# Eleven passes of a four-stage pipeline: four of them in a loop on the engines, or all written out

## The diff under test

`iterations` calls the body eleven times with the pass as a constant; the loop on the engines is gone, and with it the register arithmetic for the waits of passes 4 to 7. In all eleven passes the increments of `passed` are gone (in `normalise` and `keep_x1` on GpSimd, in `stats` and `top16` on VectorE, in `router_T` on TensorE). The operations on data, their order, the tiles and the values waited for are the same.

```diff
-        passed = one("passed")
...
-        def iterations(eng, body):
-
-
-            for i in range(DEPTH):
-                body(i, range(i + 1))
-            with eng.Fori(DEPTH, PAIRS) as i:
-                body(i, range(DEPTH))
-            for i in range(PAIRS, PAIRS + DEPTH - 1):
-                body(i, range(i - PAIRS + 1, DEPTH))
+        def iterations(body):
+
+
+            for i in range(PAIRS + DEPTH - 1):
+                body(i, range(max(i - PAIRS + 1, 0), min(i + 1, DEPTH)))
...
-            iterations(sp, body)
+            iterations(body)
...
                 pool.wait_ge(mv_ok, after(pair, 1))
-                pool.sem_inc(passed, 1)
                 g.tensor_scalar(ln[:, 0, :], mv[:, :, 1], eps, None, ALU.add).then_inc(ln_ok, 1)
...
                 pool.wait_ge(ln_ok, after(pair, 4))
-                pool.sem_inc(passed, 1)
                 for b in range(2):
...
                 dve.wait_ge(S_ok, after(pair, 8, 4 * b + c + 1))
-                dve.sem_inc(passed, 1)
                 for h in hs:
                     v.max(top[:, b, h, 0:8], S[:, b, h, :]).then_inc(max1_ok, 1)
                 for h in hs:
                     dve.wait_ge(max1_ok, after(pair, 2 * NH, b * NH + h + 1))
-                    dve.sem_inc(passed, 1)
                     v.match_replace(S1[:, h % 4, :], top[:, b, h, 0:8], S[:, b, h, :], GONE).then_inc(rep1_ok, 1)
                 for h in hs:
                     dve.wait_ge(rep1_ok, after(pair, 2 * NH, b * NH + h + 1))
-                    dve.sem_inc(passed, 1)
                     v.max(top[:, b, h, 8:16], S1[:, h % 4, :]).then_inc(max2_ok, 1)
                 for h in hs:
                     dve.wait_ge(max2_ok, after(pair, 2 * NH, b * NH + h + 1))
-                    dve.sem_inc(passed, 1)
                     v.match_replace(Sb[:, h, :], top[:, b, h, 8:16], S1[:, h % 4, :], GONE).then_inc(rep2_ok, 1)
...
                     pe.wait_ge(rlT_ok, after(i, 2, b + 1))
-                    pe.sem_inc(passed, 1)
                     r = back_to(half(1, b, L, NE), rlT[:, b, :])
```

More of the change, by code:

```diff
@@ L570, in body @@
                     shift(i2, 0, 3)
-            iterations(pool, body)
+            iterations(body)
         @block.vector
@@ L848, in body @@
                     x_after_swiglu(i3)
-            iterations(dve, body)
+            iterations(body)
         @block.scalar
@@ L1213, in body @@
                     exps(i2, 0, 2)
-            iterations(act, body)
+            iterations(body)
         @block.tensor
@@ L1661, in body @@
                     turned(6, y3T, y3T_ok, i3).then_inc(pe_y3t, 1)
-            iterations(pe, body)
+            iterations(body)
 def kernel(**inputs):
```

## The computation

```python
# layer 0: attention to the context, three experts, gate
nx = layer_norm(x, gamma, beta)
ev = softmax((nx @ Wq) @ (ctx @ Wk).T * 128**-0.5) @ (ctx @ Wv)
combined = concat([nx, ev, cond])
probs = softmax(combined @ router_W + router_b)                    # 3 experts
h = silu(combined @ e_w1 + e_b1)                                   # per expert, 256 wide
routed = sum(probs * (h @ e_w2 + e_b2))
g = sigmoid(silu(combined @ gate_w1 + gate_b1) @ gate_w2 + gate_b2)
x = x + g * (routed @ out_w + out_b)
# layer 1: windowed self attention, top-16 cross attention, SwiGLU; each
# with layer norm, scale, shift and gate computed from cond
x = x + g_msa * window_attention(modulate(ln(x)), heads=16, window=64, shift=32)
scores = q @ k.T / sqrt(8)                                         # 16 heads, 128 x 120
top_s, top_i = top_k(scores, 16)
x = x + g_mca * ((softmax(top_s) @ v[top_i]) @ w_co + b_co)
u = modulate(ln(x)) @ w_m1 + b_m1
x = x + g_mlp * (silu(u[:512]) * u[512:] @ w_m2 + b_m2)
```

## Baseline

| | before |
|---|---|
| time, median of 3 runs | 534.13 us (533.85 to 535.26) |
| profiled execution | 532.33 us |
| its span | 530.3 us |
| granted clock of TensorE, mean | 0.939 |
| busy TensorE | 422.0 us (80%) |
| busy VectorE | 408.0 us (77%) |
| busy ScalarE | 339.2 us (64%) |
| busy GpSimd | 260.7 us (49%) |
| instructions of the profile | 13345 |

### Its profile

The page is one execution under the profiler, slowest core; times in us unless marked ns, Lnnn a source line. Parts: engine busy times, 40 slices in busy tenths (PEclk is TensorE's granted clock), DMA queues, the critical chain, the costliest instruction groups (busy, mean ns, idle before and its releaser), DMA issues. The chain is left out here.

```text
span 530.3 us, 13345 instructions
## 1 busy us (share of the span) xinstructions
PE 422.0 (80%) x3497; PEld 294.5 (56%) x3497; DVE 408.0 (77%) x2038; ACT 339.2 (64%) x798; POOL 260.7 (49%) x436
## 2 busy tenths in 40 slices
PE   2995498869899889888988889879998895666345
PEld 1783275537666766476656656665676554434234
DVE  3222154999899989798989898998999899498900
ACT  1252264747689768777877779767887683566333
POOL 5403013353748384637572767357546563537422
PEclk9996798989999999999999999999999997898568
DMA  8200001000100110011001000101010001000000
GB/s 220 103 1 22 11 18 29 9 21 24 30 10 23 32 30 11 22 30 29 8 22 31 11 25 21 34 1 33 21 36 11 7 21 36 20 2 21 0 2 10
DMA packets 21417, 13.88 MB, mean 26 GB/s; under 512 B 6228, under 2 KB 20874, under 8 KB 21354
## 3 DMA queue, kind: packets, MB, share of 16 engines
q1 hardware_dynamic: 18754, 9.81, 7.2%
q0 software_dynamic: 592, 2.03, 1.2%
q10 hardware_dynamic: 2008, 1.38, 1.0%
HBM read 6.06 MB, written 1.05 MB: 13 GB/s over the span
## 5 line engine op out<-in xcount | busy, mean ns | idle before, releaser
L479 POOL TENSOR_TENSOR E_<-S,top 128x480 f32<-128x480 f32 x64 | 63.8, 1002 | 75.0 <-DVE top L644 74.7
L498 POOL TENSOR_TENSOR P<-E_,rc 128x480 f32<-128x480 f32 x64 | 66.8, 1059 | 20.2 <-DVE E_ L663 13.2
L644 DVE MAX8 top<-S 128x8 f32<-128x120 f32 x256 | 53.4, 271 | 16.7 <-ACT S L962 16.4
L656 DVE MATCH_REPLACE8 Sb<-top,S 128x120 f32<-128x120 f32 x256 | 65.6, 268 | 0.0
L648 DVE MATCH_REPLACE8 S<-top,S 128x120 f32<-128x120 f32 x256 | 65.5, 267 | 0.0
L1223 PE MATMUL ps<-kbdc,qcT 128*128 128x480 f32 x128 | 61.2, 589 | 0.7 <-ACT qcT L1065 0.7
L652 DVE MAX8 top<-S 128x8 f32<-128x120 f32 x256 | 53.1, 270 | 0.0
L1226 PE MATMUL ps<-ident,P 128*120 128x128 f32 x256 | 42.0, 297 | 11.8 <-POOL P L498 11.3
L1226 PEld LDWEIGHTS ps<-ident,P 128*120 128x120 f32 x256 | 31.9, 149 | 27.3 <-issue 15.9
L1223 PE MATMUL ps<-kbd,q1T 128*64 128x512 f32 x128 | 35.6, 662 | 12.0 <-issue 11.9
L469 POOL TENSOR_TENSOR u<-u,sa 128x256 f32<-128x256 f32 x32 | 24.9, 779 | 40.2 <-ACT u L954 36.9
(11 more groups left out here) (207 smaller groups left out, 1045.8 us busy)
## 6 DMA issues: line engine op xcount, KB each, us to landing
kbd<-k1T SPq DMA_DIRECT2D x128, 8.0 KB
kbdc<-kcT SPq DMA_DIRECT2D x128, 7.5 KB
ew<-in_L_xcond_e_w ACTq DMA_DIRECT2D x1, 1152.0 KB
xM<-xA SPq DMA_DIRECT2D x8, 128.0 KB, 2.1
xB<-xM SPq DMA_DIRECT2D x8, 128.0 KB
c<-in_ctx SPq DMA_DIRECT2D x8, 120.0 KB, 2.1
vcM<-vcA SPq DMA_DIRECT2D x8, 120.0 KB, 2.8
vcB<-vcM SPq DMA_DIRECT2D x8, 120.0 KB, 2.5
```

The lines of the kernel that those rows point to most:

```text
L479: g.tensor_tensor(E_[:, h:h + 4, :], S[:, b, h:h + 4, :], top[:, b, h:h + 4, 0:1].to_broadcast([L, 4, LC]), ALU.subtract) \
L498: g.tensor_tensor(P[:, b, h:h + 4, :], E_[:, h:h + 4, :], rc[:, h:h + 4, None].to_broadcast([L, 4, LC]), ALU.mult).then_inc(P_ok, 1)
L644: v.max(top[:, b, h, 0:8], S[:, b, h, :]).then_inc(max1_ok, 1)
L656: v.match_replace(Sb[:, h, :], top[:, b, h, 8:16], S1[:, h % 4, :], GONE).then_inc(rep2_ok, 1)
```

## Timing with the edit

New time over old: 0.9693, so faster.

| | before | after |
|---|---|---|
| time, median of 4 runs each | 533.99 us (532.37 to 535.26) | 517.34 us (516.56 to 518.89) |
| profiled execution | 532.33 us | 518.89 us |
| its span | 530.3 us | 517.1 us |
| granted clock of TensorE, mean | 0.939 | 0.931 |
| busy TensorE / VectorE | 422.0 / 408.0 us | 416.8 / 404.8 us |

The ratio of the times is 0.9693 (95% interval 0.9659 to 0.9728): 16.6 us faster, more than twice the 7.5 us that were forecast.

The account below looks back on a forecast made before the run. VectorE was taken to set the pace. From 534.1 us, 7.7 us for jump gaps and 0.3 us for increments came off, giving 526.1; 0.5 us was given back: 526.6 us, range 523.8 to 529.6.

Parts of the forecast that it names:

- The engine that sets the pace: In the rewritten stretch VectorE sets the pace, working 46.51, 45.28 and 47.54 of 50 us; TensorE at most 46.13.
- The jump: At the loop's three backward jumps VectorE loses 7.7 us of issue gaps between 160 and 440 us; writing out removes them.
- no new gap in the written code: The already written stretch, 100 to 160 us, has no issue gap on VectorE, so none is expected in the new code.
- The increments: Removing them gains nothing in the selection, where other work covers the 0.25 us pitch, and 0.3 us in GpSimd's normalisation.
- Given back: Some gaps may return as longer waits for scores, as other engines lose catch-up time (TensorE's slack under 5 us): 0.5 us.
- The way to a slower time: Fetching run-once code could stall 2.66 us twice in each of four passes: 21.3 us lost, 547.7 us; slower had chance 0.03.

## Looking back

### Why the prediction was right in its first step and wrong in its size

The kernel became 16.6 us faster (533.99 to 517.34 us), where 7.5 us were forecast. The largest part, 7.9 us, is three backward jumps, each of which held VectorE, the engine that sets the pace, for 2.6 us. The prediction had this part. It missed what lies between VectorE's operations: 2.0 us of register arithmetic for the waits, for which it had no term, and 4.6 us of increments of the semaphore `passed`, which it put at 0.3 us.

**The engine that sets the pace: right.** The argument was that VectorE bounds the passes and that its idle time is what can be gained. It worked 45.0 to 47.5 us of 50 in the looped passes before and works 46.9 to 48.2 us after. But its idle time was not all that could be gained: registers and increments sat between operations and showed almost nowhere as a wait.

**The jump: right, and only half of the gain.** The prediction took 2.6 us for each of three backward jumps, 7.7 us, and expected no new gap in the written code. With the loop of four cut into two loops of two, one jump less made the kernel 2.4 us faster, two issue gaps were left of three, and the step between the passes without a jump fell from 54.9 to 52.2 us with the register waits still there. This is the largest part of the 16.6 us. The jump is long on VectorE alone. The sequencers' rows for the line of the loop, before the change, at the end of pass 4:

```profile
L260 POOLq COMPARE_BRANCH  x1: 45/45/45, 215.0 to 215.0; - x1
L260 POOLq MOVE  x1: 34/34/34, 215.3 to 215.3; - x1
L260 ACTq COMPARE_BRANCH  x1: 54/54/54, 217.6 to 217.6; - x1
L260 ACTq MOVE  x1: 29/29/29, 217.9 to 217.9; - x1
L260 PEldq COMPARE_BRANCH  x1: 238/238/238, 218.7 to 218.7; - x1
L260 PEldq FUSED_REGOPS  x1: 41/41/41, 219.0 to 219.0; - x1
L260 DVEq COMPARE_BRANCH  x1: 63/63/63, 219.4 to 219.4; - x1
L260 DVEq FUSED_REGOPS  x1: 74/74/74, 222.6 to 222.6; - x1
```

GpSimd, ScalarE and TensorE execute the next row 0.3 us behind the compare, VectorE 3.1 us behind it (2.9 and 3.0 us at the other two jumps).

**The register arithmetic: the prediction had no term for it.** The waits of the looped passes were computed in registers, 63 operations of that kind in VectorE's pass alone. A looped pass without a jump took 52.3 us, a written one with the same increments 51.8 us: 0.5 us a pass, 2 us in four. Four loops of one pass each, for which the build left entries and compares but no register waits, took 51.8 us a pass too, so this part is the registers' and not the loop's. It lies ahead of the first maxima of the selections (0.2 us a pass) and of one product behind them (0.19 us). It showed in the profile before: a looped pass took 54.9 us and the written pass ahead of it, from the router's maximum to the router's maximum, 51.8 us; the difference of 3.1 us is more than the gap of 2.6 us. The prediction read the gap alone and never compared the passes.

**The increments: sized at 0.3 us, worth 4.6 us.** With all passes written out and the increments kept, the kernel took 521.96 us, without them 517.34 us, and a pass 51.8 and 51.1 us. The prediction looked at the selection, where increments are the most frequent, and found them hidden under value loads and replacements. That step holds nearly: with the 832 of the selection put back alone the kernel took 516.9 us, but a pass took 51.3 us instead of 51.1, and the difference stands at the first maxima, behind the first increment of a selection, where no operation covers it. And the finding was carried over to all increments. Between two short operations that depend on each other nothing covers one: from VectorE's statistics to the aggregation it was 0.63 us with the increment and is 0.52 us without, four times a pass. Laid side by side, an undisturbed pass of VectorE with and without increments differs by 0.44 us at these four places, by 0.2 us at the first maxima of the selections, and by 0.04 us at one sum of the experts. VectorE's waits before, from 160 to 440 us, had named the place, in a line that the prediction did not use (0.8 us in five waits, the longest 0.2 us):

```profile
DVE mv L635 <- DVE st L631: 0.8, 5, 0.2
```

With the increments of the statistics put back alone a pass took 51.3 to 51.8 us, and with the 64 of GpSimd's normalisation alone 51.3 us. The single times of these two kernels (522.0 and 520.7 us) are less sharp than their passes, since their runs spread by 3.3 to 3.8 us; taken at their word, the two would come to 8.1 us, more than all increments together.

What the increment costs is the place of the wait. In the trace an increment and the wait ahead of it are one instruction of the sequencer; without the increment the operation on data holds the wait itself. Written out, VectorE has 1003 such semaphore instructions with the increments and 139 without, 864 fewer for the 832 and 32. GpSimd has only 33 fewer for its 72 increments, because 39 of the waits keep an instruction of their own, and only one of the two places in a normalisation became clearly shorter (0.41 to 0.31 us from the last short operation to the scaling).

**Given back: named, and small.** The prediction gave back 0.5 us for engines that lose their slack, and put TensorE's slack under 5 us in 50; its rows say 3.9 to 6.2 us. After the change one pass took 52.5 us instead of 51.1, with 1.0 us of it a wait for TensorE, which had itself stood idle for 1.9 us shortly before without a reason in the profile. In the other passes the wait for scores stayed at 1.1 us.

**The way to a slower time: it did not come.** The prediction named stalls of a jump's size, twice a pass, for code that runs once, which would have given 547.7 us. Written out, VectorE has no wait without a reason from 160 to 430 us, and no pass is longer than 52.5 us.

**The sum.** 7.9 us for the jumps (three times 2.63, the difference between a step with a jump, 54.87 us, and one without, 52.24 us, with the loop cut in two), 2.0 us for the registers and 4.6 us for the increments make 14.5 us of the measured 16.6 us; its interval, 0.9659 to 0.9728, is 14.5 to 18.2 us. The rest is not settled. The two profiled executions are only 13.2 us apart in span (530.3 and 517.1 us): 2.9 us lie ahead of the first addition of stage 3 (in pass 3), 12.2 us in the five steps from there to pass 8, and in what follows the kernel after loses 1.9 us. TensorE's clock outside the full passes moves by as much: of the kernel after, one execution with a mean granted clock of 0.931 had a span of 517.1 us and one with 0.940 a span of 514.7 us. In the first 27 us the profiled execution after came 2.0 us ahead, more than half of it in one row of matmuls (16.0 to 18.7 us before) that started every 0.21 us before and every 0.11 us after; nothing in the change touches them. The kernel that is written out with its increments shows the same surplus in its median, 12.4 us faster than before (interval 10.0 to 13.6 us by its ratio), against 9.9 us for jumps and registers; its profiled execution is 10.2 us faster than that of the kernel before (522.15 and 532.33 us).

**What lies behind VectorE's long jump** was not tested. In one looped pass the trace has 434 records of VectorE (64 of them value loads of the replacements), against 175 of ScalarE and 126 of GpSimd; TensorE has 934. So length alone does not sort the engines, but length and something in which TensorE differs would. A load of instructions, whose engine the trace does not tell, starts 1.2 to 1.3 us behind each of VectorE's three jumps, and VectorE goes on 1.8 us behind each of these starts. The Trainium skill has figures that bear on it (Advanced Engine Details and Errata, section ISA Cache): an engine's instruction cache has 32 KB, that of TensorE 128 KB, in lines of 256 instructions, of which only two are held. By those figures the passes of ScalarE and GpSimd are shorter than one line and TensorE has the larger cache, while VectorE's 434 records are more than one line; but they are fewer than the 512 instructions of two, so the count alone does not say that its pass must be fetched again. The order of the four engines in the rows fits a pass of VectorE that has to be loaded again, and does not show it; no run here varied the length of the pass. The trace has one more sign: of its two queues that load instructions, one, with 16 KB a time, starts nothing between 208.7 and 391.6 us before, while the passes loop, and starts a load every 7 to 23 us in the same stretch after; the other, with 8 KB, loads six times from each jump of VectorE to the next. So something went on looping without loading and something else did not. The same page of the Trainium skill, section Control Flow Timing, has a compare and branch at about 108 ns; the rows show 45 to 63 ns for it on VectorE, ScalarE and GpSimd and 238 ns on TensorE. The measured values count here, and most of VectorE's 3.1 us come behind its 63 ns.

### What to carry to other kernels

When one engine sets the pace, compare the whole period of a looped pass with that of a written one before adding up gaps: gaps show the jump, but not the tenths that registers and semaphore operations add between operations. In this kernel a sequencer's operation was free under operations that cover it and cost 0.1 us between short ones that depend on each other, so ask where it stands, not how many there are. An increment behind a wait can keep that wait from being held by the operation on data. And before taking apart the cost of a loop, look whether the build still has the registers in it: a loop of one pass had none.

### What was not expected of the hardware

- A jump back cost VectorE 2.9 to 3.2 us from the compare to the next operation of its sequencer and 2.5 to 2.8 us of idle engine, and the other engines 0.3 us, in the same loop.
- Entering a loop, and a compare that does not jump, cost VectorE nothing visible: 0.33 us from one operation to the next, as in written code.
- An increment of a semaphore between two dependent short operations cost 0.11 us on VectorE and 0.10 us on GpSimd; 832 of them in the selection cost together 0.2 us a pass, which the time does not resolve.
